# Attention by pairs of steps: V products on 64-column tiles, softmax sums on 32-column tiles

**Profile.** The page is one execution under the profiler, slowest core; times in us unless marked ns, Lnnn a source line. Parts: engine busy times, 40 slices in busy tenths (PEclk is TensorE's granted clock), DMA queues, the critical chain, the costliest instruction groups (busy, mean ns, idle before and its releaser), DMA issues.

```text
span 2147.7 us, 35610 instructions; the slowest of 8 cores (2131.6 to 2147.7 us)
## 1 busy us (share of the span) xinstructions
PE 2034.7 (95%) x10980; PEld 788.3 (37%) x10980; DVE 1008.3 (47%) x1987; ACT 1578.4 (73%) x1768; POOL 121.9 (6%) x182
## 2 busy tenths in 40 slices
PE   2989999999979999989999999999999999999996
PEld 1444444444434444443333333333333233333232
DVE  2565665665567777635464533233331232221224
ACT  1545555555324555569999999999999999999993
POOL 1011001001000000000000000000000000000000
PEclk9999999999999999979999999999999999999998
DMA  9796777776435555464454454444443543444331
GB/s 209 220 249 217 240 238 225 247 227 195 133 79 176 187 196 192 161 138 89 100 109 99 87 111 98 94 94 108 97 96 84 109 99 77 104 106 89 79 89 59
DMA packets 459236, 300.96 MB, mean 140 GB/s; under 512 B 342576, under 2 KB 395824, under 8 KB 456496
## 3 DMA queue, kind: packets, MB, share of 16 engines
q1 hardware_dynamic: 428848, 205.88, 38.4%
q0 software_dynamic: 30208, 92.81, 15.4%
HBM read 248.30 MB, written 58.72 MB: 143 GB/s over the span
## 4 chain that ended last, share of the span: by engine, by line
PE 79%; DMA 7%; DVE 5%; ACT 4%; issue 4%; SPq 1%; DVEq 0%; ACTq 0%; POOLq 0%; POOL 0%
PE pb L735 25%; PE psS L711 15%; PE pb L675 10%; PE pb L765 10%; PE pb L583 6%; PE psS L555 5%; DMA gt<-WfT 3%; PE pb L749 2%; ACT Pb L923 2%; PE psS L646 1%; PE psS L571 1%; DMA gt<-WpT 1%; DVE bst L942 1%; DMA masks<-mask 1%; PE psS L540 1%
## 5 line engine op out<-in xcount | busy, mean ns | idle before, releaser
L923 ACT ACTIVATE Pb<-psS,bias 128x1024 bf16<-128x1024 f32 (+1 forms) x1056 | 1119.7, 1101 | 56.0 <-PE psS L713 50.7
L735 PE MATMUL pb<-Pb,Vr 128*128 128x512 bf16 (+14 forms) x2560 | 630.7, 344 | 1.6 <-DVE Pb L1218 0.8
L711 PE MATMUL psS<-Q_sb,Kr 64*128 64x512 bf16 (+11 forms) x1280 | 407.8, 347 | 16.5 <-DMA Vr<-V_dram 8.9
L713 PE MATMUL psS<-Q_sb,Kr 64*128 64x512 bf16 (+11 forms) x1280 | 408.3, 347 | 0.0
L765 PE MATMUL pb<-Tp,hcol 128*128 128x512 fp8e4 x1024 | 358.4, 382 | 0.0
L735 PEld LDWEIGHTS pb<-Pb,Vr 128*128 128x128 bf16 x2560 | 167.1, 97 | 265.1 <-issue 224.6
L711 PEld LDWEIGHTS psS<-Q_sb,Kr 64*128 64x128 bf16 x1280 | 102.1, 93 | 425.7 <-issue 423.3
L555 PE MATMUL psS<-xnT,Wk_sb 128*128 128x512 bf16 x1024 | 233.8, 382 | 25.2 <-DMA masks<-mask 24.6
L1218 DVE TENSOR_TENSOR Pb<-Pb,masks 128x128 bf16<-128x128 bf16 (+1 forms) x288 | 61.4, 215 | 375.9 <-ACT Pb L923 375.0
L583 PE MATMUL pb<-Wv_sb,xnT 128*128 128x512 bf16 x1024 | 232.8, 381 | 0.0
L675 PE MATMUL pb<-xoT,wft 128*128 128x512 bf16 x1024 | 228.3, 382 | 3.0 <-DVE wft L1014 3.0
(11 more groups left out here) (126 smaller groups left out, 1684.6 us busy)
## 6 DMA issues: line engine op xcount, KB each, us to landing
Kr<-K_dram SPq DMA_DIRECT2D x160, 256.0 KB, 3.0
Vr<-V_dram SPq DMA_DIRECT2D x320, 128.0 KB, 3.7
xt<-x_kv SPq DMA_DIRECT2D x64, 512.0 KB, 6.6
tab<-tabk SPq DMA_DIRECT2D x16, 1024.0 KB, 7.5
gt<-WfT POOLq DMA_DIRECT2D x32, 512.0 KB, 7.8
K_dram<-kr SPq DMA_DIRECT2D x64, 256.0 KB, 4.1
V_dram<-Vst SPq DMA_DIRECT2D x32, 512.0 KB, 7.5
gt<-WpT POOLq DMA_DIRECT2D x32, 512.0 KB, 6.9
```

Source lines behind the costliest of these rows:

```text
L711: e.matmul(b[:, off:off + width], Kr[0:64, k0:k0 + 128], Q_sb[0:64, qc + q0:qc + q0 + width], start=True, stop=True, skip_group_check=True)
L713: mm = e.matmul(b[:, 512 + off:512 + off + width], Kr[64:128, k0:k0 + 128], Q_sb[64:128, qc + q0:qc + q0 + width], start=True, stop=True, ...
L735: mm = e.matmul(cv[h][:, q0:q0 + width], Vr[:, c + 64 * h:c + 64 * h + 128], P[:, 512 * h + off:512 * h + off + width], start=first, stop= ...
L923: e.activation(out=Pb[n % NP][:].rearrange("p (h t) -> p h t", h=2)[:, :, 0:w], in_=psS[n % 2][:].rearrange("p (h t) -> p h t", h=2)[:, :, ...
```

**Old kernel.**

- median of 3 runs: 2143.37 us (2140.39 to 2150.54)
- profiled execution: its time, and the span of its slowest core: 2150.45 us, 2147.7 us
- spans of the 8 cores: 2131.6 to 2147.7 us
- TensorE matmuls busy: 2034.7 us, 95%
- ScalarE busy: 1578.4 us, 73%
- VectorE busy: 1008.3 us, 47%
- share of the last chain: PE 79%, DMA 7%, VectorE 5%, ScalarE 4%
- window 1500 to 1700 us: TensorE, ScalarE busy: 199.11 us, 190.90 us

**Task.**

```python
def attn(xn):                       # 16 heads of 64
    Q, K, V = xn @ Wq + bq, xn @ Wk + bk, xn @ Wv + bv
    Q, K = rope(Q, K)
    scores = einsum('bhqd,bhkd->bhqk', Q, K)          # masked above the diagonal
    p = softmax(scores / sqrt(64))
    return (einsum('bhqk,bhkd->bhqd', p, V)) @ Wo + bo

def ffn(xn):                        # ternary weights
    h = gelu(xn @ ternary(W_fc).T)                    # 4096 wide
    return layernorm(h) @ ternary(W_proj).T

xn = layernorm(x)
out = x + attn(xn) * silu(ffn(xn))
```

**Modification.** Steps are worked off in pairs (periods); each unit has an odd number of steps, so its last period holds one. V is stored without ones between: the two heads' V products go to column tiles 0 and 64 of the array and to one PSUM bank. The sums of P come from a block of ones, 32 columns wide: two heads by two steps are four column tiles, in a second bank, and VectorE adds the two steps' halves when it normalises a unit. Side work goes between the two scores of a period. V is loaded in one transfer in place of two, and five buffers of K and V replace four. The cut diff leaves out renamed buffers, counts of semaphores that follow from this, and the same regrouping by periods in the loops of ScalarE and VectorE.

```diff
-NSLOT = 4
-VW = 192
+NSLOT = 5
 NP = 6
-LAG = 3
...
+PERIODS = []
+ENDP = []
+for u in range(32):
+    for n in range(G0[u], G0[u + 1], 2):
+        PERIODS.append((n, min(n + 2, G0[u + 1])))
+    ENDP.append(len(PERIODS) - 1)
+NPER = len(PERIODS)
...
-WEIGH = [[] for _ in range(NSTEP + LAG)]
-for n in range(NSTEP):
-    u = STEPS[n][0]
-    WEIGH[n + LAG + (u > 0 and n == G0[u])].append(n)
-COPY_AT = {G0[u + 1] + LAG - 2: u for u in range(32)}
-NORM_AT = {G0[u + 1] + LAG - 1 + k: (u, k) for u in range(32) for k in range(7)}
+COPY_AT = {ENDP[u] + 2: u for u in range(32)}
+NORM_AT = {ENDP[u] + 2 + k: (u, k) for u in range(32) for k in range(4)}
 
 
 
@@ -72,38 +74,35 @@
 for t in range(12):
     BLOCKS += [("W", 2 * t), ("W", 2 * t + 1), ("F", 2 * t + 8), ("F", 2 * t + 9)]
 SIZE = [32 if kind == "F" else 8 for kind, k in BLOCKS]
-J0, J1, J2 = 24, G0[16] + LAG + 12, NSTEP - 4
+J0, J1, J2 = 14, ENDP[15] + 8, NPER - 2
...
 def deal(total, j0, j1):
-
-    at = [(j - LAG, STEPS[j - LAG][0]) for j in range(j0, j1)]
-    weight = [0 if u and n == G0[u] + 1 else 3 if u and n == G0[u] else 1 for n, u in at]
+    weight = [4 if j - 3 in ENDP else 2 for j in range(j0, j1)]
...
-    cv = [pb[0], pb[1]]
+    cv, cs = pb[0], pb[1]
...
-            for h in range(2):
-                e.dma_start(out=bass.AP(Vr, 8 * VW * k + 128 * h, [[NSLOT * 8 * VW, 128], [VW, 8], [1, 64]]),
-                            in_=V_dram[q, :, 1024 * r:1024 * (r + 1)].rearrange("p (c h d) -> h p c d", c=8, h=2)[h]
-                            ).then_inc(q_kv[k], 16)
+            e.dma_start(out=Vr[:, 1024 * k:1024 * (k + 1)],
+                        in_=V_dram[q, :, 1024 * r:1024 * (r + 1)]).then_inc(q_kv[k], 16)
...
-                c = VW * (8 * (i % NSLOT) + kc % 8)
+                v0_ = 1024 * (i % NSLOT) + 128 * (kc % 8)
                 for h in range(2):
-                    mm = e.matmul(cv[h][:, q0:q0 + width], Vr[:, c + 64 * h:c + 64 * h + 128],
-                                  P[:, 512 * h + off:512 * h + off + width], start=first, stop=last, skip_group_check=True)
-            mm.then_inc(s_pv, 1)
+                    e.matmul(cv[64 * h:64 * h + 64, q0:q0 + width], Vr[:, v0_ + 64 * h:v0_ + 64 * h + 64],
+                             P[:, 512 * h + off:512 * h + off + width], start=first, stop=last, tile_position=(0, 64 * h),
+                             skip_group_check=True)
+
+        def add_up(steps):
+
+            for n in steps:
+                u, q, s, pieces, w, dg = STEPS[n]
+                i = n - G0[u]
+                P = Pb[n % NP]
+                for p, (kc, q0, off, width) in enumerate(pieces):
+                    for h in range(2):
+                        c = 64 * h + 32 * (i % 2)
+                        mm = e.matmul(cs[c:c + 32, q0:q0 + width], ones_b[:, 0:32],
+                                      P[:, 512 * h + off:512 * h + off + width], start=(i < 2 and p == 0),
+                                      stop=(n + 2 >= G0[u + 1] and p == len(pieces) - 1), tile_position=(0, c),
+                                      skip_group_check=True)
+                mm.then_inc(s_pv, 1)
...
-        for j in range(NSTEP + LAG):
-            if j < NSTEP:
-                scores(j)
-            for n in WEIGH[j]:
-                weigh(n)
-            for _ in range(QUOTA[j]):
-                next(work)
-            if 6 <= j < 22:
-                spread_column_sums(j - 6)
+        for j in range(NPER + 2):
+            if j < NPER:
+                for i, n in enumerate(range(*PERIODS[j])):
+                    if i:
+                        for _ in range(QUOTA[j]):
+                            next(work)
+                    scores(n)
+            if j >= 2:
+                for n in range(*PERIODS[j - 2]):
+                    weigh(n)
+                add_up(range(*PERIODS[j - 2]))
+            if j < NPER and PERIODS[j][1] - PERIODS[j][0] == 1:
+                for _ in range(QUOTA[j]):
+                    next(work)
+            if 3 <= j < 11:
+                spread_column_sums(2 * j - 6)
+                spread_column_sums(2 * j - 5)
...
-            e.tensor_copy(out=ua[:], in_=cv[0][:])
-            e.tensor_copy(out=ub[:], in_=cv[1][:]).then_inc(s_ue, 1)
+                e.wait_ge(s_nr, 17 * u)
+            e.tensor_copy(out=cx[:], in_=cv[:])
+            e.tensor_copy(out=ua[:], in_=cs[:]).then_inc(s_ue, 1)
 
         def unit_norm(u, k):
 
             q, s = UNITS[u]
-            n = 15 * u
+            n = 17 * u
+            c0 = 0 if s else 32
+
+            def inverse(i):
+                c = slice(128 * i, 128 * (i + 1))
+                e.reciprocal(out=ua[:, c], in_=ua[:, c]).then_inc(s_nr, 1)
+
+            def times(i):
+                c = slice(128 * i, 128 * (i + 1))
+                e.wait_ge(s_nr, n + (6, 7, 9, 12)[i])
+                e.tensor_mul(cx[:, c], cx[:, c], ua[:, c]).then_inc(s_nr, 1)
+
+            def add_bias(i):
+                c = slice(128 * i, 128 * (i + 1))
+                qc = q * OWN + s * 512 + 128 * i
+                e.wait_ge(s_nr, n + (8, 10, 13, 15)[i])
+                e.tensor_scalar_add(Q_sb[:, qc:qc + 128], cx[:, c], bvc[:, q:q + 1]).then_inc(s_nr, 1)
+
             if k == 0:
                 e.wait_ge(s_ue, u + 1)
-                e.tensor_copy(out=rs[0:64, :], in_=ua[64:128, :]).then_inc(s_nr, 1)
-                e.tensor_copy(out=rs[64:128, :], in_=ub[0:64, :]).then_inc(s_nr, 1)
-                e.wait_ge(s_nr, n + 1)
-                e.tensor_copy(out=ua[64:128, :], in_=ub[64:128, :]).then_inc(s_nr, 1)
-            if 1 <= k <= 4:
-                c = slice(128 * (k - 1), 128 * k)
-                e.wait_ge(s_nr, n + 3)
-                e.reciprocal(out=rs[:, c], in_=rs[:, c]).then_inc(s_nr, 1)
-            if 2 <= k <= 5:
-                c = slice(128 * (k - 2), 128 * (k - 1))
-                e.wait_ge(s_nr, n + (4, 5, 7, 10)[k - 2])
-                e.tensor_mul(ua[:, c], ua[:, c], rs[:, c]).then_inc(s_nr, 1)
-            if k >= 3:
-                c = slice(128 * (k - 3), 128 * (k - 2))
-                qc = q * OWN + s * 512 + 128 * (k - 3)
-                e.wait_ge(s_nr, n + (6, 8, 11, 13)[k - 3])
-                e.tensor_scalar_add(Q_sb[:, qc:qc + 128], ua[:, c], bvc[:, q:q + 1]).then_inc(s_nr, 1)
+                for a in range(0, 128, 32):
+                    b = a ^ 32
+                    e.tensor_copy(out=ub[a:a + 32, c0:], in_=ua[b:b + 32, c0:]).then_inc(s_nr, 1)
+            if k == 1:
+                e.wait_ge(s_nr, n + 4)
+                if c0:
+                    for h in (0, 64):
+                        e.tensor_copy(out=ua[h + 32:h + 64, 0:c0], in_=ua[h:h + 32, 0:c0])
+                e.tensor_add(ua[:, c0:], ua[:, c0:], ub[:, c0:]).then_inc(s_nr, 1)
+                e.wait_ge(s_nr, n + 5)
+                inverse(0)
+                inverse(1)
+            if k == 2:
+                times(0)
+                inverse(2)
+                times(1)
+                add_bias(0)
+            if k == 3:
+                inverse(3)
+                times(2)
+                add_bias(1)
+                times(3)
+                add_bias(2)
+                add_bias(3)
```

More of the change, by code:

```diff
@@ L85, in deal @@
     return [total * b // run[-1] - total * a // run[-1] for a, b in zip(run, run[1:])]
-QUOTA = [0] * J0 + deal(256, J0, J1) + deal(sum(SIZE) - 256, J1, J2) + [0] * (NSTEP + LAG - J2)
+QUOTA = [0] * J0 + deal(256, J0, J1) + deal(sum(SIZE) - 256, J1, J2) + [0] * (NPER - J2)
 PER_OF = [j for j, m in enumerate(QUOTA) for _ in range(m)]
@@ L94 @@
     END[block] = PER_OF[done - 1]
-READ_AT, GATE_AT, TANH_AT, GMUL_AT, OUT_AT, OMUL_AT, FIN_AT = {}, {}, {}, {}, {}, {}, {}
+READ_AT, GATE_AT, TANH_AT, GMUL_AT, OUT_AT, FIN_AT = {}, {}, {}, {}, {}, {}
 for (kind, k), j in END.items():
@@ L98 @@
         READ_AT[j] = k
-        GATE_AT[j + 2] = k
-        TANH_AT[j + 5] = k
-        GMUL_AT[j + 7] = k
-    else:
[L103 to L106, removed]
+        GATE_AT[j + 1] = k
+        TANH_AT[j + 3] = k
+        GMUL_AT[j + 4] = k
+    else:
+        OUT_AT.setdefault(j, []).append(k)
+        FIN_AT.setdefault(j + 1, []).append(k)
+assert len(READ_AT) == 32 and sum(map(len, OUT_AT.values())) == 24
 def build():
@@ L191, in build @@
                 [(f"Pb{i}", [128, 1024], BF16) for i in range(NP)]
-                + [("ua", [128, 512], F32), ("rs", [128, 512], F32), ("hcol0", [128, HCN * 128], BF16),
+                + [("ua", [128, 512], F32), ("cx", [128, 512], F32), ("hcol0", [128, HCN * 128], BF16),
                    ("hcol1", [128, HCN * 128], BF16), ("acc0", [128, D], F32), ("acc1", [128, D], F32),
@@ L196, in build @@
     Pb = [R1[f"Pb{i}"] for i in range(NP)]
-    ua, rs, hcol, acc0, acc1, th = R1["ua"], R1["rs"], [R1["hcol0"], R1["hcol1"]], R1["acc0"], R1["acc1"], [R1["th0"], R1["th1"]]
+    ua, cx, hcol, acc0, acc1, th = R1["ua"], R1["cx"], [R1["hcol0"], R1["hcol1"]], R1["acc0"], R1["acc1"], [R1["th0"], R1["th1"]]
     R2 = region(32 * 1024,
```

(74 more changed lines are left out.)

**Outcome.** The kernel now needs 1.5% less time.

The changed kernel takes 2112.38 us (median of 4 runs, 2110.87 to 2115.64) against 2143.09 for the one before (4 runs): a ratio of 0.9853, with a 95% interval of 0.9826 to 0.988. That is 30.7 us, or 1.5%, faster. The profiled execution took 2112.78 us; its cores span 2098.6 to 2111.2 us.

The account below looks back on a forecast made before the run. TensorE and ScalarE nearly tied, ScalarE pacing plain pairs after the change; of its 50.7 us of waiting for scores, the most that can return, about 30 stay and 20 are won: 2121 us, range 2090 to 2188.

Parts of the forecast that it names:

- Four column tiles at once: Sums of P in the attention: four 32-column tiles run at once, so a pair of steps has 0.32 us of sums.
- the rival in which only two of the four run together: Sums of P: a pair costs 0.21 us more, 2.31, TensorE limits, about 2190 us; chance of slower overall 0.25.
- A change of tiling at 0.11 us: TensorE in the attention: the first matmul after a change of tiling takes 0.33 us, so a change costs about 0.11.
- ScalarE as the pace of plain pairs: Plain pairs of steps: two exponentials take 2.20 us against 2.10 on TensorE after the change, so ScalarE sets the pace.
- Unit ends: End of each of 32 units: ScalarE idle 1 us, so about 30 of the 50.7 us of waiting stay.
- the pieces on the diagonal: Diagonal steps: pieces of one step block the next step's tiles, so the sums take about 0.2 us more.
- the double share of side work behind a unit's copy: Period after a unit's copy: twice the side work, one of three reasons for 1 us of ScalarE idle per unit.
- The V transfer: Loads of V: one transfer in place of two may save a few of the 8.9 us of waiting for V.
- VectorE's longer normalisation: VectorE's normalisation of a unit: becomes longer but stays hidden; no size given.

**Why the prediction was right on the time and wrong on what paces the kernel.**

The prediction said 2121 us, a gain of 1%, with a range of 2090 to 2188; the kernel takes 2112.38, a gain of 1.5%. Its steps, one by one. (A step is 128 keys for a pair of heads, a unit one pair of heads by 512 queries, a plain step one in the middle of a unit, off the diagonal.)

**The main cause.** The attention is paced by TensorE before and after, and the change took work off TensorE. A plain step fell from 1.126 to 1.076 us (units 24 to 31), since the V products and sums of a pair of steps take 0.55 and 0.33 us in place of twice 0.54, less one more change of tiling (0.11). About a fifth of that fall is side work that the new dealing puts elsewhere: dealt evenly, a plain step takes 1.085 us. Of 33.1 us on the mean of the cores, 24.3 come from the last 16 units and 7.4 from the first 16, where the loads of V brought them. With the sums on two 64-column tiles in place of four of 32 columns, a pair's sums took 0.43 us instead of 0.33, plain steps went back to 1.122 us, and the kernel was slower than before (2161.56 us, ratio 1.0044).

**Four column tiles at once: right.** The prediction put the sums of two steps at 0.32 us; the chain shows 0.33, so the rival in which only two of the four run together falls. A change of tiling at 0.11 us held too: the V products of a pair take 0.55, of which 0.43 are two pairs of matmuls at 0.21, and two side matmuls between the scores take 0.54, of which 0.43 are two at 0.21 or 0.22. The Trainium skill, TensorEngine Tiling (Array Packing), section Key Properties, says that a change of tiling mode drains TensorE and that tiles work independently. The 0.11 us at each change and the four sums in 0.33 us agree with it.

**ScalarE as the pace of plain pairs: the step that failed.** The prediction took the 1.10 us that one exponential's record lasts as the time between two of them, made 2.20 us a pair out of it, and took the 50.7 us of ScalarE's waiting for scores as the most that could be won. That wait fell by only 14.3 us, to 36.4, while the attention became 31.8 us shorter (1185.2 to 1153.4 us). The trace before the change could have told otherwise. Its row of full-width exponentials between 960 and 2110 us (count, busy us, mean ns of one, then idle time before them and what ended it):

```profile
L923 ACT ACTIVATE Pb<-psS,bias 128x1024 bf16<-128x1024 f32 x995 | 1069.6, 1114 | 47.9 <-PE psS L713 43.1 <-issue 2.7
```

The first exponentials of the attention after the change, from ScalarE's timeline (start, length, count):

```profile
921.27 6.14 ACT L939 ACTIVATE Pb<-psS,bias 128x1024 bf16<-128x1024 f32 x6
```

and the first of the kernel before:

```profile
922.01 4.13 ACT L923 ACTIVATE Pb<-psS,bias 128x1024 bf16<-128x1024 f32 x4
```

A full-width record lasts 1.11 us, and six of them fill 6.14 us: (6.14 - 1.11) / 5 is 1.01 us from start to start, and four in 4.13 us gave the same 1.01 before the change. Consecutive records overlap by about 0.10 us, so ScalarE's own pace is about 2.02 us a pair, below TensorE's 2.06 with two side matmuls and 2.28 with three. The Trainium skill, ScalarE: Activation LUTs, section What ACT_TABLE_LOAD costs, states that back-to-back ACTIVATEs overlap by about 93 ns; these rows come near it, with 0.10 us. Before the change a plain step of 1.126 us shows next to no wait beside a record of 1.11 us, although ScalarE could have started 0.12 us earlier; so the wait that shows was no limit on the gain. With nearly half of the exponentials' width left out, plain steps stayed at 1.070 us against 1.076, and the attention became 10.3 us shorter: that is all that ScalarE, close behind TensorE, still costs.

**Unit ends: the right sign, with two of three reasons wrong.** The prediction let ScalarE stand idle for 1 us at the end of each of 32 units, for three reasons. That size was right: ScalarE idles there for 1.02 us (units 24 to 30; 0.41 before). The reason that held is the last period of a unit, which has one step and not two. From the start of a unit's last step to the next unit's first it takes 1.71 us against 1.10 before, because TensorE meanwhile has two earlier steps' products to make, and later a lone step uses two of the four tiles and pays every change of tiling by itself (0.23 us for its V products, 0.22 for its sums). That the pieces on the diagonal hold up the next tiles, at 0.2 us a period, did not show: eight matmuls of sums of unequal widths took 0.34 us. That the double share of side work behind a unit's copy costs time did not show either: dealt evenly, the last 16 units took 860.6 us against 858.5.

**The V transfer: mis-sized.** The prediction gave it a few of the 8.9 us of waiting for V. With four buffers and two transfers of 64-column runs put back, units 0 to 15 took 305.6 us against 294.9, and with the four buffers alone 297.3: the loads are worth 10.7 us, 8.3 of them the one transfer and 2.4 the fifth buffer (one execution each). That is more than the 7.4 us by which these units became faster, so on net the pairs won nothing there. In units 4 to 15 those of 25 steps took 26.4 us in place of 26.9, but the 9-step units 7, 9, 11 and 15 took 10.1 in place of 9.6, as one of their five periods holds a single step. Why these units, with the loads put back, took 3.3 us more than before the change is not shown. The rest of the kernel did not change by anything that can be read against the spread of the cores.

**VectorE's longer normalisation: hidden, as predicted.** TensorE waited 1.1 us in all for its copies of the sums and 0.6 for normalised values. The 1.4 us more behind the last exponential (36.1 against 34.7) have no cause shown.

**What the prediction did not price:** the wait that the side work covers. Its sum did count a change of tiling for each of the two scores; it did not say why they have to stand apart. With the side work behind the sums the second score waited for the exponentials in 261 places, 96.4 us in all, and the kernel took 2209.42 us. The order is what lets TensorE's sum count at all.

So the forecast came near the measured time by luck, with a wrong picture of the limit: a cap of 50.7 us, less 30 for unit ends, happened to lie near a TensorE gain of 24.3 us in the last 16 units, after what the single steps give back. The other 7.4 us are those of the first 16 units.

**What to carry to other kernels.**

Price an engine that works back to back by the starts of consecutive instructions in a full stretch, not by the length of one record; where two engines look tied, that difference decides which one paces. Small matmuls that share the array can win by running four column tiles at once, but each group pays for its change of tiling, so count the changes and the groups that cannot be filled (odd steps) first. When an order of work looks wasteful by one engine's sum, look at which wait it covers before it is taken out.

**What the runs showed of the hardware that was not expected.**

Four 32-column tiles, each reading all 128 partitions and 512 columns of its own, take 0.33 us with the change of tiling, as long as one pair of 64-column tiles with its change; with unequal pieces (eight matmuls) they still take 0.34. Exponentials of 128x1024 last 1.11 us and start 1.01 us apart, so they overlap their neighbours by about 0.10 us. A score that had to wait for an exponential took 0.37 us, against 0.32 in an unbroken chain. With V in runs of 64 columns, two transfers and four buffers the first 16 units' time differed by up to 7.4 us among the cores (302.4 to 309.7); in one transfer by 4.3, and with the fifth buffer too by 0.7.
